# GAT scores: eight of 26 chunks picked by matrix products, two of them whole ahead of the turns

**Profile.** The page is one execution under the profiler, slowest core; times in us unless marked ns, Lnnn a source line. Parts: engine busy times, 40 slices in busy tenths (PEclk is TensorE's granted clock), DMA queues, the critical chain, the costliest instruction groups (busy, mean ns, idle before and its releaser), DMA issues. The chain is left out here.

```text
span 5443.6 us, 76397 instructions
## 1 busy us (share of the span) xinstructions
PE 4185.9 (77%) x28496; PEld 2007.0 (37%) x28496; DVE 2873.9 (53%) x5736; ACT 1309.2 (24%) x2338; POOL 2972.5 (55%) x3001
## 2 busy tenths in 40 slices
PE   4477538868877877967886956999959789598795
PEld 3132214432254432353442342333324334344343
DVE  7343145556534556634546636888845355255353
ACT  0021103346513345613345611121200000000000
POOL 0677227752237752237761237766347667476674
PEclk9999569989968988968998957999979899699797
DMA  4243124422214421214431212222123234143341
GB/s 127 55 81 74 21 41 75 71 47 71 65 30 70 73 51 58 71 30 66 73 62 51 73 24 49 48 49 45 34 52 96 66 95 99 42 97 79 74 101 39
DMA packets 686215, 343.48 MB, mean 63 GB/s; under 512 B 517349, under 2 KB 609612, under 8 KB 684316
## 3 DMA queue, kind: packets, MB, share of 16 engines
q1 hardware_dynamic: 592854, 289.64, 21.5%
q0 software_dynamic: 90208, 47.12, 7.2%
q10 hardware_dynamic: 2790, 1.91, 0.1%
HBM read 225.28 MB, written 105.43 MB: 61 GB/s over the span
## 5 line engine op out<-in xcount | busy, mean ns | idle before, releaser
L2678 PE MATMUL tag_hop_ps_p<-tag_hop_mask,tag_pick_table 125*128 125x512 bf16 x4368 | 985.3, 382 | 153.7 <-DVE tag_hop_mask L2617 153.7
L2594 POOL DMA_INDIRECT tag_hop_rows<-node_table,src_ids x832 | 857.3, 1030 | 361.2 <-issue 261.8
L1185 POOL DMA_INDIRECT gat_scores_rows<-node_table,src_ids x912 | 867.9, 952 | 297.9 <-issue 276.7
L2678 PEld LDWEIGHTS tag_hop_ps_p<-tag_hop_mask,tag_pick_table 125*128 125x128 bf16 x4368 | 425.3, 98 | 675.7 <-issue 209.4
L1856 POOL TENSOR_TENSOR gat_messages_weighted<-gat_messages_wide,gat_messages_y 128x512 f32<-128x512 f32 x156 | 198.2, 1271 | 719.2 <-ACT gat_messages_wide L1813 719.2
L2201 POOL DMA_INDIRECT equi_edges_rows<-node_table,src_ids x416 | 410.5, 987 | 181.6 <-issue 123.3
L1202 ACT ACTIVATE gat_scores_bent<-gat_scores_ps_u,gat_bsum 128x512 f32<-128x512 f32 x624 | 378.0, 688 | 423.9 <-PE gat_scores_ps_u L1287 423.9
L1760 DVE TENSOR_TENSOR gat_messages_weighted<-gat_messages_ps_a,gat_messages_y 128x512 f32<-128x512 f32 x468 | 310.4, 684 | 256.8 <-PE gat_messages_ps_a L1699 249.6
L2399 DVE TENSOR_TENSOR equi_edges_prod<-equi_edges_ps_g,equi_edges_hidden 128x1024 f32<-128x1024 f32 x312 | 366.0, 1215 | 113.5 <-PE equi_edges_ps_g L2315 110.0
L1274 PE MATMUL gat_scores_ps_p<-gat_scores_mask,gat_scores_table 125*128 125x512 bf16 x1512 | 356.4, 384 | 0.0
L2724 ACT ACTIVATE tag_hop_ob<-tag_hop_ps_s 128x512 f32<-128x512 f32 x104 | 62.1, 597 | 1221.2 <-PE tag_hop_ps_s L2703 1218.8
(11 more groups left out here) (529 smaller groups left out, 6389.1 us busy)
## 6 DMA issues: line engine op xcount, KB each, us to landing
tag_hop_plc<-place_natural SPq DMA_DIRECT2D x52, 512.0 KB
sums_dram<-tag_hop_ob SPq DMA_DIRECT2D x104, 256.0 KB
tag_hop_grp<-group_natural SPq DMA_DIRECT2D x52, 500.0 KB
gat_sums<-gat_messages_ob SPq DMA_DIRECT2D x78, 320.0 KB
gat_scores_starts<-starts_dram SPq DMA_DIRECT2D x78, 256.0 KB
gat_values<-gat_scores_xs SPq DMA_DIRECT2D x78, 256.0 KB
gat_messages_values<-gat_values SPq DMA_DIRECT2D x78, 256.0 KB
gat_scores_rows<-node_table,src_ids POOLq DMA_INDIRECT x912
```

Source lines behind the costliest of these rows:

```text
L1185: pool.indirect_dma_start(rows[x % DEEP][:, r, :], None, m.table, bass.IndirectOffsetOnAxis(ap=m.src[:, c * T + r:c * T + r + 1], axis=0))\
L2594: pool.indirect_dma_start(rows[i % 2][:, r, :], None, m.table, bass.IndirectOffsetOnAxis(ap=m.src[:, 2 * i * T + r:2 * i * T + r + 1], axi ...
L2678: last = pe.matmul(ps_p[:, q, :], table[:, v, b * 128:(b + 1) * 128], mask[b][:, q, :], start=(b == 0 and v == 0), stop=(b == G1 - 1 and v ...
```

**Timings so far.**

| what | before |
|---|---|
| time, median of 3 (lowest to highest) | 5440.54 us (5437.29 to 5441.84) |
| profiled execution: its time, its span | 5445.35 us, 5443.6 us |
| TensorE busy | 4185.9 us (77%) |
| GpSimd busy | 2972.5 us (55%) |
| VectorE busy | 2873.9 us (53%) |
| ScalarE busy | 1309.2 us (24%) |
| indirect gathers in the three scores stages | 912 |

**Reference program.**

```python
xl = (x @ Wl + bl).reshape(n, H, C)
xr = (x @ Wr + br).reshape(n, H, C)
e = jax.nn.leaky_relu(xl[src] + xr[dst], NEG_SLOPE)
logits = jnp.einsum('ehc,hc->eh', e, att)
m = jax.ops.segment_max(logits, dst, num_segments=n)
...
```

**Modification.** Chunks 0, 2, 5, 8, 12, 16, 20 and 24 are picked (8 of 26), 18 are gathered. `prod` has two sets of four buffers, and a piece's set alternates with the picked chunk. Nine pieces are picked ahead of the turns (chunks 0 and 2, and the first piece of chunk 5), the first eight into the four banks `ps_u`, the ninth into `ps_p`; the other 23 are picked one a turn. The group ids of the ninth piece are loaded behind the start rows of chunk 0, and the start rows of chunks 1 and 2 behind the ids. The gather of the border rows is issued ahead of the last two scatters.

```diff
@@ -904,7 +904,7 @@
     act.activation(b["rstd"][:, :], b["rstd"][:, :], ACT.Sqrt).then_inc(s["bn_std"], 1)
 
 
-PERIOD = 4
+PICKED = (0, 2, 5, 8, 12, 16, 20, 24)
 
 
 def gat_memory(nc, st, m):
@@ -1082,9 +1082,9 @@
 
     a = m.a
     DEEP = 3
-    gathered = [c for c in range(C) if c % PERIOD]
-    PICKS = Q * len(range(0, C, PERIOD))
-    LEAD = Q + 1
+    gathered = [c for c in range(C) if c not in PICKED]
+    PICKS = Q * len(PICKED)
+    LEAD = 2 * Q + 1
     with Step(nc, f"gat_scores{layer}") as st:
         sb, ps = st.sb, st.ps
         s = st.sems("chain", "state_zeroed", *[f"src_rows{k}" for k in range(DEEP)],
@@ -1114,7 +1114,7 @@
         grp = [sb(f"grp{k}", [PN, FW], F16) for k in range(2)]
         plc = [sb(f"plc{k}", [128, FW], BF16) for k in range(2)]
         mask = [sb(f"mask{b}", [PN, FW], BF16) for b in range(G1)]
-        prod = sb("prod", [128, Q, FW])
+        prod = sb("prod", [128, 2 * Q, FW])
         rest = prod[0:PN, 0:2, :].rearrange("p q e -> p (q e)")[:, 0:BN * D]
         ps_u = [ps(f"u{q}", [128, G, W]) for q in range(Q)]
         ps_xs = ps("xs", [128, G, W])
@@ -1133,10 +1133,10 @@
 
             def load_groups(n):
                 after(sp, s["mask_made"], (n - 1) * G1)
-                sp.dma_start(grp[n % 2][:, :], m.grp_n[PERIOD * (n // Q), n % Q, :].partition_broadcast(PN))                  .then_inc(s[f"groups_loaded{n % 2}"], 16)
+                sp.dma_start(grp[n % 2][:, :], m.grp_n[PICKED[n // Q], n % Q, :].partition_broadcast(PN))                  .then_inc(s[f"groups_loaded{n % 2}"], 16)
 
             def load_places(n):
-                c, q, k = PERIOD * (n // Q), n % Q, n % 2
+                c, q, k = PICKED[n // Q], n % Q, n % 2
                 after(sp, s["selected"], n - 1)
                 sp.dma_start(plc[k][:, :], m.plc_n[c, q, :].partition_broadcast(128)).then_inc(s[f"places_loaded{k}"], 16)
 
@@ -1144,13 +1144,18 @@
             for n in range(2):
                 load_groups(n)
                 load_places(n)
-            for n in range(2, LEAD + 1):
+            for n in range(2, LEAD - 1):
                 load_groups(n)
                 load_places(n)
-            load_groups(LEAD + 1)
             sp.wait_ge(s["rows_scattered"], 16 * BN)
             sp.wait_ge(s["border_stored"], 16)
-            for c in range(DEEP):
+            load(0)
+            load_groups(LEAD - 1)
+            load_places(LEAD - 1)
+            load_groups(LEAD)
+            load_places(LEAD)
+            load_groups(LEAD + 1)
+            for c in range(1, DEEP):
                 load(c)
             for c in range(C):
                 sp.wait_ge(s["src_copied"], c + 1)
@@ -1175,10 +1180,11 @@
                         for b in blocks[v]:
                             pool.indirect_dma_start(m.starts, bass.IndirectOffsetOnAxis(ap=m.first[:, b:b + 1], axis=0),
                                                     m.h_self[:, b, :], None).then_inc(s["rows_scattered"], 16)
-                    pool.wait_ge(s["wide_stored"], 16)
-                    pool.indirect_dma_start(border[:, :], None, m.wide,
-                                            bass.IndirectOffsetOnAxis(ap=m.range_dst[:, 0:1], axis=0))\
-                        .then_inc(s["border_rows"], 16)
+                            if b == BN - 3:
+                                pool.wait_ge(s["wide_stored"], 16)
+                                pool.indirect_dma_start(border[:, :], None, m.wide,
+                                                        bass.IndirectOffsetOnAxis(ap=m.range_dst[:, 0:1], axis=0))\
+                                    .then_inc(s["border_rows"], 16)
                 if x >= DEEP:
                     pool.wait_ge(s["src_turned"], gathered[x - DEEP] + 1)
                 for r in range(R):
@@ -1250,11 +1256,12 @@
                 for j in range(G):
                     last = pe.transpose(ps_xd[:, j, :], starts[k][:, j * Q:(j + 1) * Q, :].rearrange("p q f -> p (q f)"), m.ident[:, :])
                 last.then_inc(s["dst_turned"], 1)
-                if c % PERIOD == 0:
-                    pe.wait_ge(s["selected"], Q * (c // PERIOD + 1))
+                if c in PICKED:
+                    k = PICKED.index(c)
+                    pe.wait_ge(s["selected"], Q * (k + 1))
                     after(pe, s["src_copied"], c)
                     for q in range(Q):
-                        last = pe.matmul(ps_xs[32 * q:32 * q + 32, :, :], m.stack[:, :], prod[:, q, :], start=True, stop=True)
+                        last = pe.matmul(ps_xs[32 * q:32 * q + 32, :, :], m.stack[:, :], prod[:, Q * (k % 2) + q, :], start=True, stop=True)
                 else:
                     x = gathered.index(c)
                     pe.wait_ge(s[f"src_rows{x % DEEP}"], 16 * T * (x // DEEP + 1))
@@ -1265,11 +1272,11 @@
                 last.then_inc(s["src_turned"], 1)
 
             def pick(n, groups):
-                bank = ps_u[n][:, :, :] if n < Q else ps_p[:, :]
+                bank = ps_u[n % Q][:, :, :] if n < 2 * Q else ps_p[:, :]
                 for b in groups:
                     pe.wait_ge(s["mask_made"], n * G1 + b + 1)
-                    if b == 0 and n > Q:
-                        pe.wait_ge(s["selected"], n)
+                    if b == 0 and n >= Q:
+                        pe.wait_ge(s["selected"], n - Q + 1 if n < 2 * Q else n)
                     for v in range(3):
                         last = pe.matmul(bank, table[:, v, b * 128:(b + 1) * 128], mask[b][:, :],
                                          start=(b == 0 and v == 0), stop=(b == G1 - 1 and v == 2))
@@ -1279,6 +1286,8 @@
                 if half == 0:
                     pe.wait_ge(s["src_copied"], c + 1)
                     pe.wait_ge(s["dst_scanned"], c + 1)
+                if c == 0 and half == 0:
+                    pe.wait_ge(s["selected"], 2 * Q)
                 for q in range(Q):
                     after(pe, s["u_bent"], (2 * c + half - 1) * Q + q + 1)
                     pe.matmul(ps_u[q][:, :, :], wl[32 * q:32 * q + 32, 128 * half:128 * half + 128],
@@ -1384,11 +1393,11 @@
             def select(i):
                 q, k = i % Q, i % 2
                 dve.wait_ge(s[f"places_loaded{k}"], 16 * (i // 2 + 1))
-                if i >= Q:
-                    dve.wait_ge(s["src_turned"], PERIOD * (i // Q - 1) + 1)
+                if i >= 2 * Q:
+                    dve.wait_ge(s["src_turned"], PICKED[i // Q - 2] + 1)
                 dve.wait_ge(s["picked"], i + 1)
-                dve.scalar_tensor_tensor(prod[:, q, :], plc[k][:, :], m.place[:, 0:1],
-                                         ps_u[q][:, :, :].rearrange("p g w -> p (g w)") if i < Q else ps_p[:, :],
+                dve.scalar_tensor_tensor(prod[:, i % (2 * Q), :], plc[k][:, :], m.place[:, 0:1],
+                                         ps_u[q][:, :, :].rearrange("p g w -> p (g w)") if i < 2 * Q else ps_p[:, :],
                                          ALU.is_equal, ALU.mult).then_inc(s["selected"], 1)
 
             dve.tensor_copy(m.h_self[0:PN, :, 0:D], m.h[:, :].rearrange("p (b f) -> p b f", f=D)).then_inc(s["features_ready"], 1)
@@ -1411,7 +1420,7 @@
                 dve.wait_ge(s["own_back"], v + 1)
                 dve.tensor_copy(m.h_self[0:PN, blocks[v][0]:blocks[v][-1] + 1, D:DS],
                                 ps_l[0:PN, W:W + H * len(blocks[v])].rearrange("p (b h) -> p b h", h=H)).then_inc(s["own_rows"], 1)
-            for i in range(Q):
+            for i in range(2 * Q):
                 make_masks(i + 1)
                 select(i)
```

**Estimate beforehand.** GpSimd's unbroken chain of gathers was taken to bound the scores stage of three layers, a fixed tail behind it. 5440.5 - 60.3 = 5380 us, with some first-turn stall possibly taking part back; forecast 5381 us, range 5371 to 5402.

**After the run.** The edit saved 0.99% of the run time.

The changed kernel takes 5387.79 us (median of 4, 5379.36 to 5392.52), the kernel before in the same comparison 5441.19 us (5437.29 to 5442.98): a ratio of 0.9901, 95% interval 0.9884 to 0.9918, or 53.4 us less. The profiled execution took 5389.32 us with a span of 5387.6 us, against 5443.6 us.

The account below looks back on a forecast made before the run.

Parts of the forecast that it names:

- The price of one chunk: GAT scores stage, three layers: one chunk's 16 gathers fewer on GpSimd saves 20.1 us a layer, 60.3 us in all.
- TensorE's waits for rows: GAT scores stage: TensorE was said to wait 255.0 us for gathered rows, over all 57 chunks, while GpSimd hardly idled.
- Four more pieces fit the idle time ahead of the turns: Before the turns: four more pieces, 18.3 us, fit TensorE's 22.67 us gap, except the ninth; first turn 3 to 6 us later.
- TensorE makes the delay good: In the turns: four turns need 47.6 us against 60.3 us for their three gathers, so TensorE recovers the late start.
- No new stall of GpSimd on its three buffers: Gathers in the scores stage: GpSimd's next chunk finds its buffer freed about 9 us or more ahead.
- The tail is unchanged: End of each scores stage: the time behind GpSimd's last gather is fixed and stays as before.
- The way to a slower kernel: Before the turns: nine pieces taking 9.1 us each, GpSimd waiting 21 us a layer, about 5451 us; slower given 0.03.

**Why the prediction was right.**

**The main cause.** Each scores stage ends a fixed tail behind GpSimd's last gather, and GpSimd issues its gathers without a break. The change takes 16 of them, one chunk, out of each of three layers. Busy time and issue gaps of the gathers fell by 59.9 us, the chains from first to last gather from 414.3, 414.5 and 415.1 us to 394.7, 395.3 and 394.6 us, and the kernel from 5441.19 to 5387.79 us. Leaving the 16 gathers of one chunk a layer out of the kernel before, with nothing else of the change, gave 5382.33 us against 5443.01; putting 16 gathers a layer back into the changed kernel, into a tile that nobody reads, gave 5443.16 us. The arrangement is what makes it possible to pick the eighth chunk with at most a few microseconds of it showing in the time; it gains nothing by itself.

**The price of one chunk, 20.1 us a layer, 60.3 us in all: right.** It came from the busy time and the issue gaps of the gathers together, not from the busy time alone, which would have given 45.7 us. With the gathers of a further chunk left out of the changed kernel it took 5329.98 us, 57.8 us less.

**TensorE's waits for rows: read at twice their size.** The forecast had TensorE wait 255.0 us for gathered rows, at all 57 chunks. That line of the view counts the weight load and the product behind it apart; TensorE's own waits were 124.0 us, at 28 of the 57 chunks. What was drawn from it, that TensorE waits for GpSimd and has room for more pieces, holds with the smaller number too: 41 us a layer, against 18.3 us for four pieces.

**Four more pieces fit the idle time ahead of the turns: right for three of them.** Eight pieces took 36.42 us, 4.55 each. The ninth was forecast to put the first turn 3 to 6 us later; it came 10.9 us later in the first layer, 10.1 and 10.2 us in the others. This is the term that was mis-sized: the masks waited until 830.77 us for ids whose load was issued behind the wait for the scatter and chunk 0's start rows, TensorE idled 17.02 us, and the piece then took 7.27 us instead of 4.6.

**TensorE makes the delay good: right.** Four turns of 11.9 us fit into the 60.3 us of three gathered chunks, so a late start is taken out of TensorE's waits for rows. With the ids loaded sooner the first turn came 10.3 us earlier in the first layer, 26.7 us in all three together; TensorE's own waits for rows rose by 23.5 us, from 55.8 to 79.3, and the chains did not get shorter. The time of 5382.12 us can't be told from the changed kernel's.

**No new stall of GpSimd on its three buffers: right, but in part by luck.** The forecast had each buffer freed 9 us or more ahead of GpSimd's need. The late first turn used most of that up: the buffer of the fifth gathered chunk was freed 1.1 us ahead in the first layer, 2.1 and 2.2 us in the others. By these margins a delay a few microseconds longer would have made GpSimd stand still. With the ids loaded sooner the margin is 10.8 us or more; with one gathered chunk less still, GpSimd waits for a buffer for the first time, 0.3 us over its usual gap.

**The tail is unchanged: not quite.** The forecast took the time behind the last gather as fixed. It is nearly the same work, but in the profiled pair it took 24.2 us before and 27.7 us after in the second layer, at granted clocks of 0.90 and 0.80. Over the three layers the tails grew by 3.5 us. With the ids loaded sooner the three tails were 5.2 us shorter than in the changed kernel and the span 6.6 us shorter, with chains no shorter. The tails, together with the spread of the runs (13.2 us between the lowest and the highest of the changed kernel), can cover the 7 us between the forecast of 5381 us and the median; how much of those 7 us belongs to the tails in the runs that were not profiled stays open.

**The way to a slower kernel,** nine pieces at half pace and GpSimd held up for a buffer, did not come about: one piece of nine ran slowly, the other eight at 4.55 us, and GpSimd reached its buffer 1.1 us after it was free.

**What to carry to other kernels.**

Look for the engine whose own waits are almost nil while the others wait for it: its chain of issues, gaps included, is the time of the stage, however small its share of the whole kernel (55% here). Work that moves from it to engines with waiting time gains nearly the price of what it sheds (53.4 of 60.3 us here), and work for nobody on it costs as much (55.4 us), so one run that leaves some of its issues out and one that adds some, each alone, settle such a question. A load needed ahead of a long wait has to stand ahead of that wait in its queue, even where, as here, the engine behind it can afford to wait: its delay also delays the buffers that it frees, and here about 1 us was left before GpSimd would have had to wait. And a wait that a view lists for a weight load and for its product is one wait.

**What was not expected of the hardware.**

The clock that TensorE is granted behind the last gather differs between layers of one execution that do nearly the same work there: 0.93, 0.80 and 0.81 in the changed kernel, 0.93, 0.90 and 0.81 in the kernel before, 0.92 to 0.93 in all three layers with the ids loaded sooner. Its two levels are 1.2 and 2.4 GHz. A tail took 25.1 to 25.4 us at 0.92 to 0.93 and 27.7 to 28.0 us at 0.80 to 0.81; the clock is not all of it, as the shortest tail of the two kernels, 24.2 us, had 0.90. In the changed kernel the difference shows in the last turn, whose 64 products into the logits took 1.93 us in the first layer and 3.20 and 3.30 us in the other two:

```profile
1178.50 1.93 PE L1309 MATMUL gat_scores_ps_l<-gat_scores_bent,gat_wa 128*32 128x128 f32 x64
1990.08 3.20 PE L1309 MATMUL gat_scores_ps_l<-gat_scores_bent,gat_wa 128*32 128x128 f32 x64
2802.25 3.30 PE L1309 MATMUL gat_scores_ps_l<-gat_scores_bent,gat_wa 128*32 128x128 f32 x64
```

The timelines of the three layers show no wait of TensorE over 0.76 us between the last gather and these products; that one stands in each of them, ahead of the last turn, as here in the second layer:

```profile
1983.73 2.60 PE L1293 MATMUL gat_scores_ps_u<-gat_scores_xs,gat_wl 32*128 32x512 f32 x7 [0.76 <-ACT gat_scores_bent L1208]
```

Why the clock fell ahead of them in two layers and not in the first stays open.

The Trainium skill says, in "TensorE: Matmul & The Clock Gate", Part 1, that the number of slow matmuls at the start of a kernel varies from run to run of the same kernel. No run here shows that; what these tails show, 25.2 to 28.0 us in the changed kernel, is a difference between layers of one execution.

An indirect gather's cost on GpSimd did not depend on whether anyone needed its rows: a median of 944 ns for the gathers into the tile that nobody reads as for the others, 944 or 945 ns in all six kernels, and 0.30 us of gap ahead of each.
